# Layer norm of an attention stage split over four engines, and target states stored complete in a relational graph stage

## The edit

- `weighted`: TensorE copies the sums into PSUM by a product with the identity and adds the bias row (three bf16 parts) there. ScalarE takes the squares from PSUM with the negative mean as bias and sums them in the same instruction, then normalises with a scale and a bias. VectorE multiplies by the gain, TensorE adds the shift row in the same manner, and VectorE applies the ReLU and adds the base. The parts of four chunks are at work at once.
- `relational(True)` stores sum plus root product of the target into `sum2a`, out of the `pair` tile; `zs` is scaled by 1 where the source has no incoming edge and by 0 elsewhere; `zd` and `z3d` are gone.
- `relational(False)` and the last layer read the complete states from `sum2a`.
- The second convolution's store into `x_kept` is issued by ScalarE's queue and not by SyncE's.

```diff
                         else:
                             if not (isinstance(c.index, int) and c.index + 2 >= CH):
...
-                            ready(sp, ny_ready, c)
-                            sp.dma_start(nodes_of(x_kept, c), ny[c.k][0:parts(c), :, :]).then_inc(ny_out[c.k], 16)
                             ready(sp, u_ready, c)
                             sp.dma_start(edge_cols(rows(h1), c), h_next[c.k][:, :, :]).then_inc(u_out[c.k], 16)
...
@@ -1371,6 +1371,8 @@
...
                             nc.scalar.activation(ny[c.k][:, :, :], o_ps[c.k][:, :].rearrange("p (t d) -> p t d", d=D),
                                                  ACT.Copy).then_inc(ny_ready[c.k], 1)
+                            ready(act, ny_ready, c)
+                            act.dma_start(nodes_of(x_kept, c), ny[c.k][0:parts(c), :, :]).then_inc(ny_out[c.k], 16)
                     leading(act, CH, norm, product)
...
@@ -1621,7 +1623,7 @@
...
                     if stats:
-                        st.link(dve.tensor_tensor(pair[:, 0:D], lead[:, :], extra[:, :], ALU.add))
+                        st.link(dve.tensor_copy(pair[:, 0:D], lead[:, :]))
...
@@ -1997,22 +1999,50 @@
...
-                y = two("y", [P, T, D])
+                n = two("n", [P, T, D])
...
-                sq = two("sq", [P, T, D])
+                sq = sb("w1_sq", [P, T, D], F32, ctx)
...
-                mean = two("mean", [P, T])
+                minus = two("minus", [P, T])
...
+                inv = two("inv", [P, T])
+                shift = two("shift", [P, T])
...
+                y_ps = [ps(f"w1_y_ps{k}", [P, T * D], ctx) for k in range(2)]
+                v_ps = [ps(f"w1_v_ps{k}", [P, T * D], ctx) for k in range(2)]
...
+                def part(f, half, k, lag):
+                    if not isinstance(half, int) or 0 <= 2 * half + k - lag < CH:
+                        f(at(half, k - lag))
...
+                def lagged(eng, turn, most, st=None):
+                    pairs = CH // 2
+                    for i in range(4):
+                        turn(i // 2, i % 2)
...
+                    with eng.Fori(3, pairs) as i:
+                        if st:
+                            st.repeat(i, 3, per)
+                        turn(i, 0)
+                        turn(i, 1)
+                    if st:
+                        st.repeated(pairs - 3, per)
+                    for i in range(2 * pairs, CH + most):
+                        turn(i // 2, i % 2)
...
@@ -2023,73 +2053,117 @@
...
-                        free(sp, y_ready, c)
+                    def fetch(c):
                         sp.dma_start(base[c.k][:, :, :], edge_cols(rows(x1d), c)).then_inc(base_in[c.k], 16)
-                        if not (isinstance(c.index, int) and c.index == 0):
-                            store(prev(c))
-
-                    def store(c):
+                    def late(c):
                         ready(sp, y_ready, c)
                         sp.dma_start(edge_cols(rows(x2), c), full[c.k][:, :, :]).then_inc(y_out[c.k], 16)
-                    streamed(sp, CH, loads, early, lambda c: None)
-                    store(at(CH // 2, 0))
+                        if not (isinstance(c.index, int) and c.index + 2 >= CH):
+                            fetch(at(c.half + 1, c.k))
+                    fetch(at(0, 0))
+                    fetch(at(0, 1))
+                    streamed(sp, CH, loads, early, late)
                     for k in range(2):
-                        n = CH // 2 + (1 - k)
-                        sp.wait_ge(s_out[k], 16 * n)
-                        sp.wait_ge(y_out[k], 16 * n)
...
+                    def biased(c):
+                        ready(pe, s_ready, c)
+                        free(pe, normed, c)
+                        nc.tensor.matmul(y_ps[c.k][:, :], ident[:, :], s[c.k][:, :, :].rearrange("p t d -> p (t d)"),
+                                         start=True, stop=False, skip_group_check=True)
+                        add_row(y_ps[c.k][:, :], ADD_BIAS_L1).then_inc(y_made[c.k], 1)
+                    def shifted(c):
+                        ready(pe, g_ready, c)
+                        free(pe, y_ready, c)
+                        nc.tensor.matmul(v_ps[c.k][:, :], ident[:, :], n[c.k][:, :, :].rearrange("p t d -> p (t d)"),
+                                         start=True, stop=False, skip_group_check=True)
+                        add_row(v_ps[c.k][:, :], ADD_LN_B).then_inc(v_made[c.k], 1)
+                    def turn(half, k):
+                        part(shifted, half, k, 3)
+                        part(biased, half, k, 0)
+                    lagged(pe, turn, 3)
                 @block.scalar
                 def _(act):
-                    def scale(c):
-
+                    def spread(c):
+                        ready(act, meant, c)
+                        for t in range(T):
+                            last = nc.scalar.activation(sq[:, t, :], y_ps[c.k][:, t * D:(t + 1) * D], ACT.Square,
+                                                        bias=minus[c.k][:, t:t + 1], accum_out=var[c.k][:, t:t + 1])
+                        last.then_inc(summed[c.k], 1)
+                        ready(act, summed, c)
+                        nc.scalar.activation(sd[c.k][:, :], var[c.k][:, :], ACT.Sqrt, bias=eps[:, :],
+                                             scale=1.0 / D).then_inc(rooted[c.k], 1)
+                    def norm(c):
                         ready(act, inverted, c)
+                        free(act, v_made, c)
                         for t in range(T):
-                            last = nc.scalar.activation(y[c.k][:, t, :], y[c.k][:, t, :], ACT.Copy,
-                                                        scale=mean[c.k][:, t:t + 1])
-                        last.then_inc(scaled[c.k], 1)
-
-                    def norm(c):
-                        if not (isinstance(c.index, int) and c.index == 0):
-                            scale(prev(c))
-                        squares(act, y[c.k][:, :, :], sq[c.k][:, :, :], centred, squared, c)
-                        deviation(act, var[c.k][:, :], sd[c.k][:, :], summed, rooted, c)
-                    each_chunk(act, CH, norm)
-                    scale(at(CH // 2, 0))
+                            last = nc.scalar.activation(n[c.k][:, t, :], y_ps[c.k][:, t * D:(t + 1) * D], ACT.Identity,
+                                                        bias=shift[c.k][:, t:t + 1], scale=inv[c.k][:, t:t + 1])
+                        last.then_inc(normed[c.k], 1)
+                    def turn(half, k):
+                        part(norm, half, k, 2)
+                        part(spread, half, k, 1)
+                    lagged(act, turn, 2)
                 @block.vector
                 def _(dve):
                     st = Steps(dve, step)
                     st.link(dve.memset(s[1][:, :, :], 0.0))
-                    def front(c):
+                    def chained(c):
                         st.link(dve.tensor_copy(cur[:, :, :], slots[:, bass.ds(c.index, 1), :, :]
                                                 .rearrange("p o s t -> p (o s) t")))
                         ready(dve, m_in, c, 16)
                         st.link(dve.tensor_tensor(am[:, :, :], m[c.k][:, :, :], bc(cur[:, ATTENTION, :], T), ALU.mult))
                         dve.sem_inc(m_used[c.k], 1)
                         free(dve, s_out, c, 16)
+                        free(dve, y_made, c)
                         sum_along(dve, st, s, am, cur[:, SAME_PREV, :], c)
                         dve.sem_inc(s_ready[c.k], 1)
-                        st.link(dve.tensor_tensor(y[c.k][:, :, :], s[c.k][:, :, :], rb(BIAS_L1, T), ALU.add))
-                        centre(dve, st, y[c.k][:, :, :], mean[c.k][:, :], T, centred, c)
-
-                    def middle(c):
-                        v = y[c.k][:, :, :]
-                        ready(dve, scaled, c)
-                        st.link(dve.tensor_tensor(v, v, rb(LN_G, T), ALU.mult))
-                        st.link(dve.tensor_tensor(v, v, rb(LN_B, T), ALU.add))
+                    def means(c):
+                        ready(dve, y_made, c)
+                        st.link(dve.reduce_sum(minus[c.k][:, :], y_ps[c.k][:, :].rearrange("p (t d) -> p t d", d=D), AX.X))
+                        dve.tensor_scalar(minus[c.k][:, :], minus[c.k][:, :], -1.0 / D, None,
+                                          ALU.mult).then_inc(meant[c.k], 1)
+                    def inverse(c):
+                        ready(dve, rooted, c)
+                        st.link(dve.reciprocal(inv[c.k][:, :], sd[c.k][:, :]))
+                        dve.tensor_tensor(shift[c.k][:, :], minus[c.k][:, :], inv[c.k][:, :],
+                                          ALU.mult).then_inc(inverted[c.k], 1)
+                    def gained(c):
+                        ready(dve, normed, c)
+                        dve.tensor_tensor(n[c.k][:, :, :], n[c.k][:, :, :], rb(LN_G, T), ALU.mult).then_inc(g_ready[c.k], 1)
```

(96 more changed lines are left out.)

## The program it belongs to

```python
# L1: attention over the edges of a target, then a layer norm
out = jax.ops.segment_sum(msg * mean_attn[:, None], dst, num_segments=num_nodes)
out = out + bias
mu = out.mean(axis=-1, keepdims=True)
var = ((out - mu) ** 2).mean(axis=-1, keepdims=True)
out = (out - mu) * jax.lax.rsqrt(var + LN_EPS) * ln_g + ln_b
return jax.nn.relu(out)

# L2: two relational convolutions with a batch norm between them
agg = jax.ops.segment_sum(x[src], dst * R + edge_type, ...)
mean = agg / jnp.maximum(cnt, 1.0)
return jnp.einsum('nrd,rdo->no', mean, W) + x @ root + bias
```

## Baseline

| What | Value |
|---|---|
| Median of 3 runs | 6207.25 us (6207.14 to 6246.65) |
| Profiled execution: own time / span | 6242.43 us / 6240.7 us |
| VectorE (DVE) busy | 4685.7 us, 75% |
| TensorE (PE) busy | 3717.4 us, 60% |
| GpSimd (POOL) busy | 3195.2 us, 51% |
| ScalarE (ACT) busy | 2019.1 us, 32% |
| Mean granted clock of TensorE | 0.689 of full speed |
| Moved by DMA | 771.74 MB, mean 124 GB/s |

### Profiler output for the unedited kernel

The page is one execution under the profiler, slowest core; times in us unless marked ns, Lnnn a source line. Parts: engine busy times, 40 slices in busy tenths (PEclk is TensorE's granted clock), DMA queues, the critical chain, the costliest instruction groups (busy, mean ns, idle before and its releaser), DMA issues. The chain is left out here.

```text
span 6240.7 us, 83465 instructions
## 1 busy us (share of the span) xinstructions
PE 3717.4 (60%) x20547; PEld 2945.3 (47%) x20547; DVE 4685.7 (75%) x9952; ACT 2019.1 (32%) x4524; POOL 3195.2 (51%) x3171
## 2 busy tenths in 40 slices
PE   6415445555665499996000588887788874545443
PEld 3202223232222299996000476775788873444442
DVE  9868867885676577776888688886567767888886
ACT  0013323442233244342233233342233323444443
POOL 7524447776666455550000444442555537777775
PEclk8756665555566598786555699998677776665665
DMA  2126643336999554440333566663999974343342
GB/s 54 37 70 185 190 147 92 101 102 116 160 165 162 121 96 88 85 91 21 99 108 110 96 123 126 129 122 89 206 246 240 243 206 115 104 111 108 107 113 63
DMA packets 518233, 771.74 MB, mean 124 GB/s; under 512 B 191131, under 2 KB 210053, under 8 KB 518150
## 3 DMA queue, kind: packets, MB, share of 16 engines
q1 hardware_dynamic: 412430, 670.05, 31.6%
q0 software_dynamic: 101024, 99.79, 21.1%
q10 hardware_dynamic: 4696, 1.07, 0.1%
HBM read 426.51 MB, written 348.28 MB: 124 GB/s over the span
## 5 line engine op out<-in xcount | busy, mean ns | idle before, releaser
L811 POOL DMA_INDIRECT ra_g<-x,last_i x392 | 374.8, 956 | 413.8 <-DVEq L2383 304.0
L811 POOL DMA_INDIRECT rb_g<-sum2a,last_i x392 | 409.1, 1044 | 329.4 <-DVEq L2383 204.2
L811 POOL DMA_INDIRECT a_g<-h,last_i x392 | 385.8, 984 | 307.0 <-DVEq L1847 196.5
L1888 PE MATMUL rb_m_ps<-wrel,rb_by_rel 128*128 128x64 f32 x3136 | 479.6, 330 | 77.8 <-DVEq L2400 77.8
L1888 PEld LDWEIGHTS rb_m_ps<-wrel,rb_by_rel 128*128 128x128 f32 x3136 | 474.1, 245 | 85.8 <-DVEq L2400 85.8
L811 POOL DMA_INDIRECT cb_g<-sum0a,last_i x392 | 400.2, 1021 | 213.6 <-issue 119.0
L811 POOL DMA_INDIRECT ca_g<-x_info,src_i x392 | 387.4, 988 | 159.7 <-issue 119.8
L822 POOL DMA_INDIRECT out<-a_y,out_i x392 | 394.7, 1007 | 139.8 <-issue 118.2
L811 POOL DMA_INDIRECT a_g<-sum2b,last_i x392 | 400.8, 1022 | 119.4 <-issue 119.4
L1888 PE MATMUL a_m_ps<-wrel,a_by_rel 128*128 128x64 f32 x3136 | 425.1, 305 | 0.0
L1888 PEld LDWEIGHTS a_m_ps<-wrel,a_by_rel 128*128 128x128 f32 x3136 | 419.6, 221 | 0.0
(11 more groups left out here) (620 smaller groups left out, 10560.0 us busy)
## 6 DMA issues: line engine op xcount, KB each, us to landing
x_info<-nf_x SPq DMA_DIRECT2D x48, 528.0 KB
z_nodes<-nf_z SPq DMA_DIRECT2D x49, 512.0 KB, 3.0
rb_nz<-z_nodes SPq DMA_DIRECT2D x49, 512.0 KB, 12.3
nf_x<-in_x SPq DMA_DIRECT2D x48, 512.0 KB
cb_nx<-in_x SPq DMA_DIRECT2D x48, 512.0 KB
x_kept<-cb_ny SPq DMA_DIRECT2D x48, 512.0 KB
rb_nx<-x_kept SPq DMA_DIRECT2D x48, 512.0 KB, 9.9
out<-rb_ny SPq DMA_DIRECT2D x48, 512.0 KB, 8.3
```

What stands on the lines that cost most here:

```text
L811: return pool.indirect_dma_start(out=tile, out_offset=None, in_=dram_t, in_offset=bass.IndirectOffsetOnAxis(ap=idx, axis=0))
L1888: last = nc.tensor.matmul(m_ps[:, t * D:(t + 1) * D], by_rel[:, rr, t * P:(t + 1) * P], wrel[:, which, rr, :], start=(rr == 0), stop=(rr = ...
```

## On the chip

Faster: a run takes 2.8% less time than it did.

The changed kernel takes 6044.32 us (median of 4 runs, 6037.22 to 6050.64), the kernel before 6210.12 us: a ratio of 0.972, 95% interval 0.9681 to 0.9758, about 166 us less. The profiled execution took 6048.21 us.

A forecast was written before the change was run, and what follows sets the result against it. VectorE was taken to bound the weighting, and DMA engines (95% busy), with TensorE and VectorE next, the second relational stage. 6207 - 115 - 105 + 5 - 10 = 5982 us; predicted 5985, 8 in 10 between 5925 and 6065.

The forecast's parts named there:

- The weighting, forecast 115 us less: Attention weighting: VectorE gives up four 128x512 passes a chunk; 49 chunks at about 2.4 us less each save 115 us.
- The pace before: Attention weighting, old kernel: 36 chunks between 3,100 us and the stage's end near 3,455, so about 9.8 us a chunk.
- The step that ScalarE stays near 4.5 us: Attention weighting: sixteen narrow ScalarE operations instead of eight, 0.25 us busy each, stay near 4.5 us a chunk beside TensorE's products.
- The second relational stage, forecast 105 us less: Second relational stage: two reads and one write of 12.8 MB and a VectorE pass a chunk go, saving 105 us.
- 160 us for 38.5 MB: Second relational stage: removed traffic alone, at 239 GB/s, would free 160 us; cut to 105 for gathers, TensorE and VectorE.
- The first relational stage, forecast 5 us more: First relational stage: a 12.8 MB write goes, but eight narrow ScalarE copies and a store in 256-byte pieces cost 5 us more.
- The second convolution, forecast 10 us less: Second convolution: node store issued from ScalarE ends its 234 us buffer wait earlier, but queues are about full: 10 us less.
- The strongest way to the other side: Weighting: dear summing squares and low-clock fp32 products make 12 us a chunk, 120 us more; kernel near 6270; slower over 1%: 0.02.
- Its other half: Second relational stage, in the same opposing case: held by TensorE, it gives back only 60 us.

## Looking back

### Why the prediction was right in direction and range, and the forecast saving a third too large

The forecast was 5985 us, some 225 less than before, with a range of 5925 to 6065; measured were 6044 us, 166 less. The main cause of the gain is the weighting stage, from which four passes of VectorE over 128x512 went: from its first chained step to its end it took 477.6 us before and 387.0 after. With the new weighting alone in the old kernel it took 387.2 us, and the kernel took 0.9833 of the time before (0.9784 to 0.9882), which is 1.7 of the 2.8%. The second cause is the traffic of the second relational stage: with two loads and a store of 12.8 MB put back there, and no engine work, the stage went from 735 to 789 us (old code: 794 and 812) and the kernel from 0.9723 to 0.9834 of the time before. By their stages the parts that were changed save 154 to 172 us together, which agrees with the 166 of the medians.

**The weighting, forecast 115 us less, measured 90.6: the mechanism was right, its sizes were off.** The pace before was read as 9.8 us a chunk, as if the last chained step came at the end of the stage near 3,455 us; it started at 3444.5, and between the first and the last finished chunk the pace was 9.5. After it was forecast at 7.0 to 7.5 and was 7.5: VectorE's busy time fell from 8.0 to 5.5 us a chunk as forecast, but its idle time rose from 1.5 to 2.0. A term was left out: with a chunk's parts spread over four turns the first finished chunk came 21.4 us after the stage's first chained step and not 14.4, so 7 of the 97.5 us that the pace saves are lost. The step that ScalarE stays near 4.5 us with TensorE's products beside it had ScalarE's work too low: 201.5 us in 40 chunks is 5.0 us a chunk, as the eight squares that also sum bring eight more instructions that read the accumulator, 85.9 us busy in 300 us. Neither engine's total sets the pace, though. By the order in the traces VectorE's work and the part of ScalarE's normalisation that VectorE must wait for follow each other in a loop; no run eased that loop alone. With the bias and shift products left out TensorE's busy share fell from 90 to 49%, the stage only from 387 to 380 us, and VectorE's wait of 1.25 us a chunk for TensorE became one of 1.10 us for ScalarE: either way round takes nearly as long.

**The second relational stage, forecast 105 us less, measured 57 to 75: this is the larger miss.** The forecast took 160 us for 38.5 MB at the stage's mean rate of 239 GB/s and cut it to 105, as the gathers stay and TensorE and VectorE come next. Both terms were mis-sized. The mean rate counts the time of the gathers, which fetch rows one by one by an index: 33.6% of the engines' time for 12 of 167 MB; the removed transfers went through the other queue, which moved 155 MB in 61.7% of 700 us, 359 GB/s, so an estimate of their cost is 38.5 MB / 359 GB/s = 107 us. Between that and the measured 57 to 75 lie 32 to 50 us, as the next engines come next at once. A chunk took 14.3 to 14.6 us with the old code and 13.2 to 13.4 with the new, and each relief after that gives little: 8 of TensorE's 48 products a chunk less gave a stage of 723 us, a sixth of the traffic less (queues from 93 to 73% busy) 726 us, and ScalarE's order changed, so that nearly all of VectorE's wait of 1.7 us a chunk for it went, 723 us, all from 730 to 737 in three traces of the changed code. In the last one waits for loads of 49 us in 500 took the place of the one that went. So no single engine paces the stage now: relieving TensorE by a sixth of its products, the queues, or the chain through VectorE and ScalarE alone gave at most 2% of it. Which of them would have to be relieved together to free more wasn't tried. With the transfers put back SyncE's queue also waited 44.9 us in 600 for the added store to leave its tile, so how much of their price is the DMA engines' load and how much such waits is open.

**The VectorE pass that went with the traffic** was priced in no term of its own. Put back without the transfers it cost the stage 11 to 18 us for 33 us of busy time, and the whole kernel 34 us by its timed runs; of these 18 lie, in the one trace, in a stage whose code is the same, and their cause is open. With the transfers back and the pass out the stage was only 5 us faster than with both, less than two traces of the old code differ. So beside the full queues the pass was worth little.

**The first relational stage, forecast 5 us more, measured 3 more** (878.0 and 880.6 us). Eight narrow copies for one wide one put ScalarE from 272 to 317 us busy in 700, with slack to spare. The stage took 878 and 881 us with the old code and 878 to 885 in eight traces with the new, so the store in 256-byte pieces did little harm. The Trainium skill, page "DMA: Bandwidth & Descriptors", section "Why small descriptors are slow (HBM only)", says that each packet inside a DMA engine carries a fixed cost of about three cycles, which for 256 bytes is 27%. The trace agrees in direction: the queue that carries this store moved 77.84 MB in 33.4% of 700 us before and 65.29 MB in 30.5% after, 3.0 and 3.3 us a MB. But the queues' share in all fell from 67 to 59%, as a table of the same size went, and no engine's wait for that store is in the trace, so the price does not show in the time.

**The second convolution, forecast 10 us less, measured 9** in the first pair of traces (668.6 and 659.8 us); seven later traces with the new code had 635.5 to 645.3 us against 653.6 with the old one. Old and new traces overlap (659.8 is above 653.6), so the size of the gain is uncertain. Issued from ScalarE's queue, the store of the node rows is under way as soon as they are made, and ScalarE's wait of 234 us in 550 us for that buffer, 183 us in the kernel with the new weighting alone, went; a wait of 128 us for TensorE took part of its place. Nothing else in this stage was changed, but no run made this change alone, so its size in the kernel's time is not shown.

The strongest way to the other side, a weighting stage held at 12 us a chunk by dear squares and slow fp32 products, had both its conditions (an extra 0.27 us instruction beside every square, TensorE at 0.50 throughout) but they did not add up to a wait: a chunk took 7.5 us. Against the forecast's own 9.8 us a chunk its price would have been 49 times 2.2, 108 us, and not 120. Its other half, a second relational stage that gives back only 60 us, came near in size (57 to 75), but TensorE alone did not hold the stage.

### What to carry to other kernels

When transfers are taken out of a stage whose queues are 95% busy, price the bytes at the rate of the queue that carries them, in its own share of the time, and not at the mean rate of all queues: here 107 and not 160 us. That is the ceiling of the gain; look how far the next engines are from full. Here TensorE was near 90% and the stage gave back 57 to 75 us. When passes are moved from a full engine to idle ones, count what of the new engine's work lies in series with the old one's order of instructions; that part, not the new engine's busy share, is what the stage pays. And read a stage's pace from its own first and last instruction of one kind, not from a window that holds an assumed end.

### What the runs showed of the hardware

- TensorE was 269.93 of 300 us busy in the weighting and its granted clock was 0.50, the 1.2 GHz level, in every stretch of 50 us; with the bias and shift products left out it was busy 122.45 of 250 us and the clock 0.60. The relational stages, busy 88 to 91%, had 0.91 and 0.80. The Trainium skill, page "TensorE: Matmul & The Clock Gate", section "Part 1: The HAM clock gate (the "warmup" mystery)", ties the clock to how busy the array is; by the profile's busy time the weighting and its shortened form stand in the other order here, and the measurement stands. What in the products makes the difference was not tested.
- Fewer products do not shorten TensorE's time in proportion: with 17% of a stage's products left out an instruction of the rest went from 320 to 340 ns and the clock from 0.80 to 0.76, so that TensorE's busy time went from 12.2 to 11.1 us a chunk, 9% less.
- A ScalarE square of 128x64 with a sum along its row runs as two instructions of 377 and 272 ns, which overlap; the pair passes every 0.29 us.
- Stages whose code was the same differ between traces: the scores with their softmax took 814 to 860 us, while the new weighting came out at 387.0 to 387.2 us in eight.
- The gathers' share of the DMA engines' time is not fixed by their bytes: 33.6% for 11.98 MB in 700 us before, 41.0% for 11.47 MB in 600 us after, and 28.3% for 11.26 MB in 600 us with a sixth of the other traffic left out.
